# Routing of the first sequence moved from the expert layers into the stage before each of them, and later experts' weight preparation split between the steps

## The diff under test

A class `Routing` holds the tiles and semaphores of the routing. It is made before the stage in front and is given to it. That stage does the first sequence's routing up to the gates; the expert layer does what is left (transpose of the gates, their copy and store, high and low parts of x), then starts its steps. Of the weights, three experts' high parts of w1 (`PER` is 2) and the first group of w2 are made before the steps, the rest between them.

```diff
-def kernel_attention_stage(core, w, ahead):
+def kernel_attention_stage(core, w, ahead, routing):
 # gpsimd, at its end
+                routing.mask(pool)
+                routing.front.on_gpsimd(pool, 0)
 # vector, in the loop over sequences b
                     if b + 2 < B:
                         normalise(b + 2)
+                    if b == B - 2:
+                        dve.wait_ge(added, 2)
+                        routing.front.ln.moments_of(dve, 0)
+                        routing.widen(dve)
+                    if b == B - 1:
+                        routing.make_bias(dve, bank[:, Q + 1, 0:EXPERTS])
                     dve.wait_ge(gathered, b + 1)
...
                     if b + 1 < B:
                         key_features(b + 1)
+                    if b == B - 2:
+                        routing.front.normalise(dve, 0)
+                    if b == B - 1:
+                        for t in (33, 34, 35, 40, 41, 42, 43, 44, 45, 46, 47, 48):
+                            routing.on_vector(dve, 0, t, bank[:, Q, :])
                     add_out(b)
 # scalar
+                        for c in range(2):                      # b == B - 1
+                            routing.on_scalar(act, 0, (20, 24)[c], bank[:, Q + c, :])
...
+                routing.on_scalar(act, 0, 38, None)
 # tensor
                     mm.then_inc(headed, 1)
+                    if b == B - 1:
+                        pe.wait_ge(q_ready, 8 * B)
+                        for c in range(2):
+                            routing.on_tensor(pe, 0, (18, 22)[c], bank[:, Q + c, :], False)
                     pe.wait_ge(blocks_made, b + 1)
...
                     if b + 1 < B:
                         query_features(b + 1, range(4))
+                    else:
+                        routing.on_tensor(pe, 0, 28, bank[:, Q, :])
+                        routing.shift_logits(pe, bank[:, Q + 1, 0:EXPERTS])

+class Routing:      # on_vector, on_scalar, on_tensor: the ops of mixture_layer's route(b, t), moved
+    def __init__(self, core, ctx, name, raw):
+        self.front = Front(core, ctx, second_eps=ROUTER_EPS)
+        self.rank = self.chosen = self.logit          # one tile where there were three
...
+    def widen(self, dve):          # scaled router weights, broadcast shift: 2 small ops
+    def make_bias(self, dve, at):  # 1 small op
+    def shift_logits(self, pe, at):
+        pe.matmul(at, self.shift_wide[:], self.raw.router_w[:], start=True, stop=True)
+    def mask(self, pool):          # memset and affine_select of 128 x 64

-def mixture_layer(core, name, raw, out_dram=None, behind=None):
+def mixture_layer(core, name, raw, routing, out_dram=None, behind=None):
 # gpsimd
-                front.on_gpsimd(pool, 0)
-                pool.memset(earlier[:], 1.0)
-                pool.affine_select(out=earlier[:], ...)
 # vector
-                route(0, 2)
-                dve.tensor_scalar(wr_scaled[:], ...)
-                dve.tensor_copy(shift_wide[:], ...)
                 dve.wait_ge(raw.small_in, 64)
+                for t in (25, 26):
+                    route(0, t)
                 for e in range(PER):
                     rest_w1(e)
-                route(0, 12)
-                for t in (25, 26, 29, 30):
-                    route(0, t)
                 for g in range(2):
                     fold_b1(g)
-                for e in range(PER, 2 * PER):
-                    rest_w1(e)
-                dve.tensor_tensor(bias[:], ...)
-                for t in (33, 34, 35):
-                    route(0, t)
-                gated_at = {max(8 + HC * q, (11, 13)[min(q, 1)]): q for q in range(TOTAL // HC - 2)}
+                rest_w1(PER)
+                gated_at = {8 + HC * q: q for q in range(TOTAL // HC - 2)}
                 for n in range(TOTAL):
-                    if n < 6:
-                        for t in ((40, 41), (42,), (43, 44), (45, 46), (47,), (48,))[n]:
-                            route(0, t)
...
-                        if at in (6, 7):
-                            rest_w1(g * PER + at - 6)
+                    if n % HC == 0 and 1 <= n // HC < E - PER:
+                        rest_w1(n // HC + PER)
+                    if n in (2, 3):
+                        route(0, (29, 30)[n - 2])
 # scalar
-                for e in range(E):
+                route(0, 54)
+                for e in range(PER + 1):
                     cut_w1(e)
-                for t in range(0, 25):
-                    route(0, t)
                 cut_w2(0)
-                cut_w2(1)
-                route(0, 38)
                 for n in range(TOTAL):
...
-                    if n == 10:
-                        route(0, 54)
+                    if n == 1:
+                        cut_w2(1)
+                    if n % HC == 2 and PER < n // HC + PER + 1 < E:
+                        cut_w1(n // HC + PER + 1)
 # tensor
+                route(0, 52)
                 fold_shift(0)
-                pe.matmul(bank[:, TURN, E * HC:E * HC + E], shift_wide[:], raw.router_w[:], ...)
                 fold_shift(1)
-                for t in range(0, 29):
-                    route(0, t)
                 for n in range(TOTAL):
...
-                    if n == 9:
-                        route(0, 52)

-def recurrent_stage(core, w, ahead):
+def recurrent_stage(core, w, ahead, routing):
+    ROUTED = ALL - UNITS - 4                         # 44 of 64 units
-        front = Front(core, ctx)
+        front = Front(core, ctx, shared=routing.front)
-        square, y, y_t = sb("square", ...), sb("y", ...), sb("y_t", ...)
+        o_t, y_t = y, square
 # gpsimd: mask at u == ROUTED, front.on_gpsimd at u == ROUTED + 3
 # vector, in the loop over units u
+                    t = u - ROUTED
+                    if t == 0:
+                        dve.wait_ge(added, 2)
+                        routing.front.ln.moments_of(dve, 0)
+                    if t == 2:
+                        dve.wait_ge(ahead.small_in, 64)
+                        routing.widen(dve)
+                    if t == 5:
+                        dve.wait_ge(front.turned, 2 * B)
+                        routing.front.normalise(dve, 0)
+                    if t == 12:
+                        routing.make_bias(dve, bank[:, FRONT + 1, 0:EXPERTS])
+                    if 12 <= t <= 14:
+                        routing.on_vector(dve, 0, 33 + t - 12, bank[:, FRONT, :])
+                    if t == 17:
+                        dve.wait_ge(gates_out, B)
+                    if 17 <= t <= 25:
+                        routing.on_vector(dve, 0, 40 + t - 17, None)
 # scalar: on_scalar 20, 24 at t == 8, 9 (behind projected, 10 * B), 38 at t == 15
 # scalar, tail part 1
                         wait_past(act, meaned, n * 2)
+                        wait_past(act, out_done, n)
 # tensor: on_tensor 18, 22 at t == 7, 8 (behind silu_ready, 2 * B), 28 and shift_logits at t == 10
```

More of the change, by code:

```diff
@@ L1207, in kernel_attention_stage @@
         den, inverse_t = sb("den", [P, T]), sb("inverse_t", [P, P])
+        routing.compare_in(sb("above", [P, BANK])[:], sb("equal", [P, BANK])[:])
         def cols(c):
@@ L1604, in load, with compare_in, step, after @@
             self.load_group(sp, g)
-def mixture_layer(core, name, raw, out_dram=None, behind=None):
+class Routing:
+    def __init__(self, core, ctx, name, raw):
+        self.core, self.raw = core, raw
+        E = EXPERTS
+        core.stage = name + "_f"
+        self.front = Front(core, ctx, second_eps=ROUTER_EPS)
+        core.stage = name + "_r"
+        s_ = core.sem
+        sb = lambda n, shape, dtype=F32: core.sbuf(ctx, n, shape, dtype)
+        self.mask_made, self.prep, self.prep_mm, self.widened = s_("mask_made"), s_("prep"), s_("prep_mm"), s_("widened")
+        self.routed, self.steps, self.exped, self.gates_made, self.kept = (
+            s_("routed"), s_("steps"), s_("exped"), s_("gates_made"), s_("kept"))
+        self.gates_turned, self.gates_copied, self.gates_out = s_("gates_turned"), s_("gates_copied"), s_("gates_out")
+        self.wr_scaled, self.shift_wide, self.bias = sb("wr_scaled", [P, E]), sb("shift_wide", [P, P]), sb("bias", [P, E])
+        self.earlier = sb("earlier", [P, E, E])
+        self.logit, self.e_ = sb("logit", [P, TILES, E]), sb("e", [P, TILES, E])
+        self.row_max, self.row_sum, self.row_inv = sb("row_max", [P, TILES]), sb("row_sum", [P, TILES]), sb("row_inv", [P, TILES])
+        self.rank = self.chosen = self.logit
+        self.above = self.equal = None
+        self.gates, self.gates_rows = sb("gates", [P, E, TILES]), sb("gates_rows", [E * TILES, P])
+    def compare_in(self, above, equal):
+        shape = dict(i=TILES, e=EXPERTS)
+        self.above, self.equal = (a.rearrange("p (i e o) -> p i e o", **shape) for a in (above, equal))
+    def mask(self, pool):
+        pool.memset(self.earlier[:], 1.0).then_inc(self.mask_made, 1)
+        pool.wait_ge(self.mask_made, 1)
```

(165 more changed lines are left out.)

47 lines of the change are left out of this document (12 added, 35 removed).

## The program it belongs to

```python
def _L1_ffn_ref(x, router_ln_scale, router_ln_bias, router_w, router_b,
                expert_ln_scale, expert_ln_bias, w1, b1, w2, b2):     # 8 experts, hidden 512, top 2
    logits = _ln(xf, router_ln_scale, router_ln_bias) @ router_w.T + router_b
    probs = softmax(logits); topw, topi = top_k(probs, 2); topw = topw / sum(topw)
    gates = zeros((T, E)).at[arange(T)[:, None], topi].set(topw)
    def expert(ls, lb, W1, B1, W2, B2):
        return gelu(_ln(xf, ls, lb) @ W1.T + B1) @ W2.T + B2
    return einsum('te,etd->td', gates, vmap(expert)(...))

x = x + _L1_attn_a_ref(_layernorm(x), ...)      # linear attention
x = x + _L1_ffn_ref(_layernorm(x), ...)         # experts
x = x + _L1_attn_b_ref(_layernorm(x), ...)      # recurrent stage
x = x + _L1_ffn_ref(_layernorm(x), ...)         # experts
```

## Baseline

| | before |
|---|---|
| time, median of 3 (lowest to highest), us | 3071.13 (3054.17 to 3074.24) |
| profiled execution, its own time, us | 3066.74 |
| its span in the profile, us | 3065.0 |
| mean granted clock of TensorE, share of full | 0.939 |
| busy: PE / DVE / ACT / POOL, us | 2782.3 / 2402.9 / 2179.0 / 283.7 |
| first expert layer begins, us from the span's start | 1988.6 |
| second expert layer begins | 2662.5 |

### One profiled run, no edit

One profiled execution on the slowest core, in us unless ns is written; L12 is line 12 of the kernel. 1 busy time (PEld: TensorE's weight loads), 2 busy tenths in 40 slices (PEclk: granted clock), 3 DMA queues, 4 the chain that ended last, 5 costly groups with the idle time before them and its releaser, 6 DMA issues. The chain is left out here.

```text
span 3065.0 us, 52586 instructions
## 1 busy us (share of the span) xinstructions
PE 2782.3 (91%) x19478; PEld 1579.7 (52%) x19478; DVE 2402.9 (78%) x3684; ACT 2179.0 (71%) x3833; POOL 283.7 (9%) x462
## 2 busy tenths in 40 slices
PE   6859999869999999977999989999999677799999
PEld 4644444423333333353444356678888444578887
DVE  6678999399999999848999655477777788677776
ACT  2357888659999999974888833268888554388887
POOL 1030000020000000030000020010000334300000
PEclk9979999879999999996999979989999888799999
DMA  1043220040000001024221030011111366211111
GB/s 30 0 129 70 43 38 7 5 114 23 17 18 22 22 22 23 2 75 104 44 43 23 2 85 1 1 39 46 46 48 51 114 176 175 86 47 55 53 52 46
DMA packets 96490, 153.02 MB, mean 50 GB/s; under 512 B 16081, under 2 KB 40689, under 8 KB 96241
## 3 DMA queue, kind: packets, MB, share of 16 engines
q1 hardware_dynamic: 96240, 149.74, 19.3%
HBM read 119.29 MB, written 29.62 MB: 49 GB/s over the span
## 5 line engine op out<-in xcount | busy, mean ns | idle before, releaser
L842 DVE TENSOR_REDUCE nested_a_halves<-banks 128x2 f32<-128x1024 f32 x512 | 613.0, 1222 | 63.9 <-PE banks L934 60.6
L889 ACT ACTIVATE nested_a_p<-banks 128x512 f32<-128x512 f32 x1024 | 553.8, 598 | 119.2 <-PE banks L964 96.7
L842 DVE TENSOR_REDUCE wide_a_halves<-banks 128x2 f32<-128x1024 f32 x512 | 594.0, 1218 | 34.2 <-PE banks L934 33.1
L889 ACT ACTIVATE wide_a_p<-banks 128x512 f32<-128x512 f32 x1024 | 553.9, 598 | 45.6 <-PE banks L964 34.2
L1793 DVE TENSOR_TENSOR mix_e_h_low<-mix_e_h,mix_e_h_high 128x512 fp32r<-128x512 f32 x512 | 350.4, 688 | 175.6 <-ACT mix_e_h_high L1922 168.2
L1937 ACT ACTIVATE mix_e_h<-banks,mix_b_folded 128x512 f32<-128x512 f32 x512 | 353.4, 691 | 109.3 <-PE banks L1999 109.0
L977 PE MATMUL banks<-nested_a_p,nested_values 128*32 128x256 f32 x4096 | 334.9, 407 | 0.0
L977 PE MATMUL banks<-wide_a_p,wide_values 128*32 128x256 f32 x4096 | 321.4, 392 | 0.0
L1922 ACT ACTIVATE mix_e_h_high<-mix_e_h 128x512 fp32r<-128x512 f32 x512 | 319.8, 625 | 0.0
L934 PE MATMUL banks<-nested_k_stack,nested_q_stack 48*128 48x512 f32 x1024 | 269.9, 522 | 41.8 <-DMA nested_q_stack<-nested_q_parts 21.4
L964 PE MATMUL banks<-nested_q_stack,nested_k_stack 50*128 50x512 f32 x1024 | 255.1, 430 | 11.1 <-ACT nested_a_p L889 10.2
(11 more groups left out here) (350 smaller groups left out, 3910.4 us busy)
## 6 DMA issues: line engine op xcount, KB each, us to landing
mix_e_gate<-mix_gates_t SPq DMA_DIRECT2D x128, 256.0 KB, 3.2
rec_k_p<-rec_k_rows SPq DMA_DIRECT2D x64, 256.0 KB
rec_v_p<-rec_v_rows SPq DMA_DIRECT2D x128, 128.0 KB
nested_q_stack<-nested_q_parts SPq DMA_DIRECT2D x96, 128.0 KB
nested_q_parts<-nested_q_cut SPq DMA_DIRECT2D x16, 512.0 KB
nested_k_parts<-nested_k_cut SPq DMA_DIRECT2D x16, 512.0 KB
nested_k_stack<-nested_k_parts SPq DMA_DIRECT2D x32, 256.0 KB
mix_raw_w<-L_ffn_w_t SPq DMA_DIRECT2D x16, 512.0 KB, 9.2
```

Of the source, the lines that this page charges most:

```text
L842: dve.tensor_reduce(halves[:, half, i, 2 * a:2 * a + 2], bank[:, at:at + 2, :], AX, ALU.max).then_inc(maxed, 1)
L889: act.activation(p[:, kt % 4, j, :], bank[:, ST + n % RING, :], ACT.Exp, scale=scale).then_inc(probs, 1)
```

## Expected

Each expert layer's first Gelu was taken to wait for a serial routing and weight chain, with TensorE setting the pace behind the start. Gross 24 us less 9 paid in front gave 15 us less, 3053 us, range 3038 to 3068.

## On the chip

The kernel now needs 0.66% less time.

| | before | changed |
|---|---|---|
| time, median of 20 each, us | 3071.85 | 3047.28 |
| lowest to highest | 3054.17 to 3086.19 | 3029.85 to 3066.88 |
| ratio, 95% interval | | 0.9934 [0.9917, 0.9951] |
| profiled execution, span, us | 3065.0 | 3042.1 |
| mean granted clock | 0.939 | 0.945 |

The ratio is 20.3 us less, with an interval from 15.1 to 25.5 us; the two medians differ by more, 24.6 us. The spans of the two traces differ by 22.9 us, but not all of that is the change. Its marks are starts of ops: the last add to x of one stage to that of the next (the first expert layer, "experts 1", ends, and the recurrent stage begins, with the recurrent stage's first statistics op; the second, "experts 2", ends with the span). The marks are rounded, so a length can be 0.1 us off. The code in the first column is the same in all kernels.

What follows compares the result with a forecast made beforehand.

Steps and rivals of the forecast that it cites:

- within 1%: Whole kernel: about 3053 us, 0.5% less than 3066 to 3071 us; chance of within 1% 0.85.
- routing and weight preparation: At both seams, a serial chain the first Gelu waits for, starting 19.8 and 20.5 us after the stage in front.
- The starts: At each seam about 9.5 us is left ahead of the first Gelu, so it starts some 10.5 us earlier.
- The stalls of the first steps: Expert layers' first steps lose part of their stalls (late gates, VectorE busy with top 2): 1.5 us a seam.
- What the stages in front pay: Linear attention and the recurrent stage take on the moved work: 4 us and 5 us, 9 us together.
- linear attention: Stage before the first seam: TensorE's transposes and router matmuls cost about 3.5 us, the last add some 0.5; together 4.
- the top 2 hides beside the output matmuls: Linear attention: VectorE's top 2, about 6.5 us, fits beside 7.41 us of output matmuls; only the last add shows.
- the recurrent stage: Stage before the second seam: VectorE gets about 11 us more, half shows, 5 us, with GpSimd's 2 us inside.
- gross 24 less 9: Both seams gain 24 us gross, the stages in front pay 9 us: 15 us less in all.
- The way to the slower side: Recurrent stage shows 11 us plus 3 of GpSimd, linear attention pays 10, starts gain 9 each: 3077 us; chance of over 1% slower 0.03.

## Review

### Why the prediction was right, and where its sum was off

The prediction said 3053 us, 15 us less, within 1%. Measured were 3047.28 us, a ratio of 0.9934 with an interval of 15.1 to 25.5 us less. In the traces the four touched stages are 16.4 us shorter, and 16.0 us in a second trace of the changed kernel.

The main cause is the move of the first sequence's routing out of the start of the expert layers. With the routing moved and the weights prepared as before, the four stages took 1259.5 us and the kernel 0.9927 of the time before: all of the gain. With the weights split alone they took 1281.3 us, against 1276.4 of the kernel before, and the kernel was 0.3% slower. The prediction named "routing and weight preparation" as one chain in front of the first Gelu. That step failed for the second half: ScalarE's eight weight parts (5 us) run beside TensorE's first 32 short matmuls, the fold of the shift. Kept in front, they delayed the first output matmul of the first expert layer by 1.6 us, and the steps behind it, with fewer weights to cut between them, won 1.4 us back.

The starts: 10.5 us each was forecast from the first Gelu, which did come 13.1 and 11.4 us earlier. But the first Gelu is not what the layer is paid for. With the weights split alone it came 2.8 us earlier, the first output matmul 0.1 and 0.6 us, and nothing was gained. By the first output matmul the starts gave 9.2 and 8.5 us, 17.7 together where the sum had 21.

The stalls of the first steps were the term most mis-sized: 1.5 us a layer was forecast, 6.8 and 3.8 us came between the first output matmul and the layer's first add to x, where the first 512 tokens are finished (that add came 16.0 and 12.3 us earlier). Half of it, 5.4 us over both layers, is idle time of TensorE that is gone. The other half, 5.2 us, is the same matmuls at a granted clock of 1.00, where it was 0.95 and 0.97; the sum had no term for a higher clock in the steps. Two causes were shown by putting each back into the changed kernel. VectorE's top 2 in the first six steps cost 3.6 to 6.0 us over both layers, and TensorE waited 1.87 us for VectorE again. With the transpose, copy and store of the gates put back to steps 9 and 10, the layers took 3.4 to 5.8 us more, nearly all of it waiting: TensorE waited 2.43 us for the output bank, as it had 2.42 us in the kernel before, and the clock stayed at 1.00. What brings the clock down in the old first steps was not shown: with the top 2 put back it was 0.98, and 0.98 too in one layer of the changed kernel's second trace.

What the stages in front pay: 4 us was forecast for linear attention, and it took 203.7 to 204.9 us in five traces with the routing in it, against 199.0 in the kernel before and 200.6 in the one with the weights split alone: 3 to 6 us. Without the moved ops it was back at 199.0 us. That the top 2 hides beside the output matmuls was right: the gates were done 2 us before the last add could start. For the recurrent stage 5 us was forecast as VectorE's added work, and 274.7 to 278.8 us came, against 271.8 and 272.0: 3 to 7. That VectorE's work is in the way there is seen in the waits: in the last 77 to 82 us of the stage GpSimd waited 17.6 us for VectorE in the changed kernel and 3.6 us in the kernel before. How much of the price it makes stays open. With the moved ops left out the stage still took 274.7 us, while GpSimd waited 33.6 us for its loads, where it had waited 23.8 us in the kernel before; whether these later loads belong to the change is not known.

So gross 24 less 9 was forecast, 27.6 less 11.2 came in the first pair of traces. That the two sums end 1.4 us apart is partly luck: the start was 3 us too large, the stalls 7.6 us too small, the stages in front 2 us too small. The way to the slower side did not open: neither front stage paid more than about 7 us in any trace.

The distance between forecast and median need not be the change's. From the start to the layer ahead of linear attention, the same instructions took 1770.9 to 1788.8 us in eight traces, 18 us apart, about as much as the change is worth. Of the 22.9 us between the spans of the first pair, 6.5 us are this.

In the first 40 us of an expert layer TensorE's granted clock rose from 0.74 to 0.91 and 0.85. The Trainium skill, "TensorE: Matmul & The Clock Gate", Part 1, says that the clock is held at 1.2 GHz by default and released to 2.4 GHz by recent activity of the array. The traces show both levels: in the changed kernel 0.50 over the 6.83 us of the fold of the shift (32 one-column matmuls) at the start of the second expert layer, and 1.00 from 40 to 100 us into the first.

### What to carry to other kernels

A serial chain at the head of a pipelined stage can be moved beside a stretch of the stage in front in which the engines that it needs wait for another. Measure such a start at the first op of the engine that sets the pace and where the first piece of work is complete, not at the op that waited longest. When a change comes in two halves, run each alone: here one was the whole gain and the other, in the traces, worth nothing. Where a change is worth half a per cent, compare the stages it touches, not the spans.

### What the runs showed of the hardware

- A small VectorE op can be held for the length of a GpSimd op. The gates op takes 0.27 us alone and 2.43 us when it starts 0.49 us into GpSimd's 2.79 us subtraction; both end within 0.2 us of each other. In the kernel before, VectorE's two weight parts took 5.48 us beside GpSimd's 5.15 us, and 1.41 us for the two before that subtraction began. The Trainium skill, "SBUF — State Buffer", in its section on the two separate sides, states that a VectorE op with two SBUF inputs and a GpSimd op that reads SBUF take a shared port pair in turn: whichever starts first has it for the whole instruction, and the other is blocked. The traces agree: both VectorE ops have two inputs in SBUF, and GpSimd's subtraction started first.
- The changed kernel's 20 executions lay between 3029.85 us at a mean granted clock of 0.951 and 3066.88 us at 0.935, with the same instructions.
- Thirty-two one-column matmuls, the fold of the shift, took 4.54 us at the start of the changed kernel's first expert layer, at a mean granted clock of 0.78, and 6.83 us at that of the second, where it was 0.50 throughout. Sixteen took 1.84 us at 1.00 and 3.55 us at 0.50.
